# Last layer of a four-layer recurrent model: reordered step sizes, last C row, last tile sum and last gates

### What is the reference?

```python
def _selective_scan(u, dt, A, Bm, Cm, D_param):
    dA = jnp.exp(dt[..., None] * A)
    dBu = (dt * u)[..., None] * Bm[:, :, None, :]
    def step(h, inp):
        dA_t, dBu_t, C_t = inp
        h = dA_t * h + dBu_t
        y = jnp.einsum('bdn,bn->bd', h, C_t)
        return (h, y)
    ...
    return y + u * D_param
...
s = _L3_attn_ref(xn, ...)          # projections, conv, softplus step sizes, scan, y * silu(z), W_out
g = _silu(_L3_ffn_ref(xn, ...))    # top-2 experts with capacity, gelu, weighted sum
x = x + s * g
```

### Which lines change?

Four moves in the last layer. `step_sizes(1)` goes from ahead of the taps of chunk 3 to behind the first scan; GpSimd's first dBu then waits only for the first quarter; of the 32 token dispatches 16 instead of 18 go ahead of the first tile, and the slot at which TensorE takes the dispatched rows back is 15 instead of 14. The C row of the last tile is written to the decays' banks 4 and 5 once the last scan has read them. The last tile's product is not added by TensorE: VectorE adds it to y from PSUM and then gates; the two late output projections go to banks 6 and 7, with both first halves behind the loop. ScalarE makes its last four scaled identities (`experts(63)`) before, not after, the table load and the two silus.

```diff
-        XE_SLOT, UP_SLOT, UP_STEP, MIX_SLOT = 14, 18, 4, 54
-        EARLY = 18
+        XE_SLOT, UP_SLOT, UP_STEP, MIX_SLOT = 15, 18, 4, 54
+        EARLY = 16
...
+            def last_c_row():
+                pe.wait_ge(M["scan"], NTL)
+                hf, n, _ = TILES3[NTL - 1]
+                for j in range(2):
+                    t0 = hf * HALF + j * CH
+                    mm = pe.matmul(pair(2)[:, j * CH:(j + 1) * CH], sel3[:, STATE + n, :], bc_parts[:, t0:t0 + CH], start=True, stop=True)
+                mm.then_inc(M["c_ps"], 1)
...
-                return pe.matmul(ps[:, 2 + c, :], W3("W_out")[:, k * P:(k + 1) * P], chunk(sz[:, k, :], c),
+                return pe.matmul(ps[:, 4 + c, :], W3("W_out")[:, k * P:(k + 1) * P], chunk(sz[:, k, :], c),
...
-            for i, (hf, n, cb) in enumerate(TILES3):
+            for i, (hf, n, cb) in enumerate(TILES3[:NTL - 1]):
...
+                if i + 1 == NTL - 1:
+                    last_c_row()
                 pe.wait_ge(M["hc"], i + 1)
...
-                if i + 1 < NTL:
+                if i + 1 < NTL - 1:
                     c_row(*TILES3[i + 1][0:2])
...
-                if i == NTL - 3:
-                    pe.wait_ge(M["scan"], NTL)
-                    part_out(2, 0)
-
+
+            part_out(2, 0)
             part_out(3, 0)
...
                 if i == NTL - 1:
+                    experts(i)
                     act.preload_act_table_set("silu_and_others")
                     act.wait_ge(M["dbu"], NTL)
                     for c in range(NCH // 2):
                         act.wait_ge(M["g_ps_out"], c + 1)
                         act.activation(chunk(gate, c), chunk(g_raw, c), ACT.Silu).then_inc(M["g_sb"], 1)
+                    continue
                 experts(i)
...
             step_sizes(0)
-            step_sizes(1)
             taps(3, 3, 1)
...
-                dve.tensor_tensor(hc[i % 2], hst[i % 2], pair(3), ALU.mult).then_inc(M["hc"], 1)
+                dve.tensor_tensor(hc[i % 2], hst[i % 2], pair(3 if i < NTL - 1 else 2), ALU.mult).then_inc(M["hc"], 1)
...
                 scan(i)
+                if i == 0:
+                    step_sizes(1)
...
             for j in range(2):
-                dve.wait_ge(M["y"], NTL + j)
-                last = chunk(sz[:, NB - 1, :], 2 + j)
-                dve.tensor_tensor(last, last, ps[:, j, :], ALU.mult).then_inc(M["yz"], 1)
+                dve.wait_ge(M["y"], NTL - 1 + j)
+                dve.wait_ge(M["hc"], NTL)
+                last, sum_ = chunk(sz[:, NB - 1, :], 2 + j), hc[(NTL - 1) % 2][:, j * CH:(j + 1) * CH]
+                step(dve.tensor_tensor(sum_, sum_, ps[:, j, :], ALU.add))
+                dve.tensor_tensor(last, last, sum_, ALU.mult).then_inc(M["yz"], 1)
...
                 if n == 0:
-                    pool.wait_ge(M["du"], max(i // STATE + 1, NB))
+                    pool.wait_ge(M["du"], i // STATE + 1)
```

More of the change, by code:

```diff
@@ L1970, in l3_pe @@
                                    start=False, stop=True, skip_group_check=True)
-                    if i == NTL - 1:
+                    if i == NTL - 2:
                         mm.then_inc(M["y"], 1)
-                if i < NTL - 1:
+                if i < NTL - 2:
                     mm.then_inc(M["y"], 1)
@@ L2288, in l3_dve @@
                 dve.wait_ge(M["o_ps"], c + 1)
-                dve.tensor_tensor(chunk(gate, c), chunk(gate, c), ps[:, 2 + c, :], ALU.mult).then_inc(sg_done, 1)
+                dve.tensor_tensor(chunk(gate, c), chunk(gate, c), ps[:, 4 + c, :], ALU.mult).then_inc(sg_done, 1)
                 dve.wait_ge(sg_done, NCH * 3 + j + 1)
```

### Where does the old version spend its time?

One profiled execution on the slowest core, in us unless ns is written; L12 is line 12 of the kernel. 1 busy time (PEld: TensorE's weight loads), 2 busy tenths in 40 slices (PEclk: granted clock), 3 DMA queues, 4 the chain that ended last, 5 costly groups with the idle time before them and its releaser, 6 DMA issues.

```text
span 820.3 us, 13288 instructions
## 1 busy us (share of the span) xinstructions
PE 693.9 (85%) x4698; PEld 348.7 (43%) x4712; DVE 631.5 (77%) x1273; ACT 495.2 (60%) x726; POOL 438.3 (53%) x422
## 2 busy tenths in 40 slices
PE   5976988989889968879999989994777888888997
PEld 2322543444457743434444444541223444444453
DVE  3886687888447736878899724498999999899996
ACT  4892647888945537635666653578454556455473
POOL 2995207776816643221000020048999999999962
PEclk9997999999979978969999999896999999999999
DMA  7702000001171139000000000305447443545441
GB/s 241 292 0 103 4 1 1 12 28 34 34 208 44 45 106 254 2 1 2 2 2 2 3 1 1 128 26 185 155 162 259 153 166 138 197 163 179 151 170 51
DMA packets 32081, 75.98 MB, mean 93 GB/s; under 512 B 5215, under 2 KB 15656, under 8 KB 30992
## 3 DMA queue, kind: packets, MB, share of 16 engines
q1 hardware_dynamic: 27696, 67.41, 24.5%
q0 software_dynamic: 4320, 7.72, 2.8%
HBM read 59.29 MB, written 17.01 MB: 93 GB/s over the span
## 4 chain that ended last, share of the span: by engine, by line
PE 32%; DVE 31%; issue 18%; ACT 10%; POOL 3%; DMA 2%; SPq 2%; DVEq 0%; ACTq 0%; POOLq 0%
DVE band L2266 7%; DVE arena L2259 6%; PE ps L902 4%; DVE ttr_out L1056 4%; DVE xq L1056 4%; PE ps L1772 2%; PE ps L880 2%; ACT ps L2135 2%; PE ps L738 2%; ACT arena L972 1%; PE ps L1545 1%; PE ps L868 1%; PE ps L1312 1%; PE ps L232 1%; PE ps L748 1%
## 5 line engine op out<-in xcount | busy, mean ns | idle before, releaser
L2259 DVE TENSOR_TENSOR_SCAN arena<-ps,arena 128x1024 f32<-128x1024 f32 x64 | 146.6, 2291 | 18.7 <-ACT ps L2135 9.9
L972 ACT ACTIVATE arena<-ps 128x1024 f32<-128x1024 f32 x128 | 125.0, 1024 | 34.3 <-PE ps L891 25.2
L2135 ACT ACTIVATE ps<-arena,negA 128x1024 f32<-128x1024 f32 x64 | 71.5, 1118 | 102.6 <-DVE arena L2259 102.3
L1969 PE MATMUL ps<-band,w 128*128 128x512 f32 x256 | 120.1, 592 | 0.0
L2266 DVE TENSOR_TENSOR band<-arena,ps 128x1024 f32<-128x1024 f32 x64 | 76.5, 1196 | 2.3 <-PE ps L1854 2.3
L2334 POOL TENSOR_TENSOR arena<-arena,gate 128x1024 f32<-128x1024 f32 x32 | 75.5, 2365 | 4.1 <-DMA gate<-b_dram 3.2
L2334 POOL TENSOR_TENSOR arena<-arena 128x1024 f32<-128x1024 f32 x32 | 75.2, 2365 | 0.4
L1171 POOL COPY arena<-arena 128x128 f32<-128x128 f32 x32 | 8.4, 295 | 120.4 <-PE ps L902 104.6
L1854 PE MATMUL ps<-xq,sel 128*128 128x512 bf16 x115 | 36.0, 385 | 42.2 <-DVE band L2266 39.9
L902 PE MATMUL ps<-arena 128*32 128x256 f32 x1024 | 70.0, 393 | 1.0 <-ACT arena L972 1.0
L1969 PEld LDWEIGHTS ps<-band,w 128*128 128x128 f32 x256 | 48.6, 190 | 40.2 <-issue 30.6
(11 more groups left out here) (416 smaller groups left out, 1646.3 us busy)
## 6 DMA issues: line engine op xcount, KB each, us to landing
gate<-b_dram SPq DMA_DIRECT2D x32, 512.0 KB, 3.9
arena<-b_dram SPq DMA_DIRECT2D x32, 512.0 KB, 4.4
wf<-pack1f_dram SPq DMA_DIRECT2D x1, 3076.0 KB, 13.5
wf<-bias_rows SPq DMA_DIRECT2D x1, 3072.0 KB, 10.9
exp_in<-band SPq DMA_DIRECT2D x2, 1032.0 KB, 5.0
exp_out<-band SPq DMA_DIRECT2D x2, 1024.0 KB, 16.5
e_in<-band SPq DMA_DIRECT2D x2, 1024.0 KB, 20.0
arena<-e_out SPq DMA_DIRECT2D x4, 512.0 KB, 5.8
```

What stands on the lines that cost most here:

```text
L972: act.activation(probs[g % 2][:, 2 * pr:2 * pr + 2, :, :].rearrange("p h k n -> p (h k n)"), PAIRS[l][("S2", i, b)], ACT.Exp).then_inc(A[" ...
L1969: mm = pe.matmul(ps[:, j, :], ident, hc[i % 2][:, j * CH:(j + 1) * CH], start=False, stop=True, skip_group_check=True)
L2135: act.activation(dA_ps, dt3[:, cb, hf * HALF:(hf + 1) * HALF], ACT.Exp, scale=negA[:, cb * STATE + n:cb * STATE + n + 1]).then_inc(M["dA"], 1)
L2259: dve.tensor_tensor_scan(hst[i % 2], dA_ps, dbu[i % 4], 0.0, ALU.mult, ALU.add).then_inc(M["scan"], 1)
```

### How long did it take before?

| what | value |
|---|---|
| median of 3 runs | 824.84 us (820.6 to 827.43) |
| profiled execution, its own time | 822.09 us |
| span of the profiled execution | 820.3 us |
| busy: PE / DVE / ACT / POOL | 85% / 77% / 60% / 53% |
| scan, L2259 | 64 x 2291 ns; idle before it 18.7 us, of which 9.9 until ACT's decays (L2135) |
| product with C, L2266 | 64 x 1196 ns; idle before it 2.3 us, until PE's C row (L1854) |
| chain that ended last | PE 32%, DVE 31%, issue 18%, ACT 10%, POOL 3% |

### What was expected?

The prediction took VectorE, with a scan and a product per tile (2.29 + 1.20 us), as the bound in the 64 tiles. Only the end counted: 824.84 - 2.6 = 822.2 us; likeliest 822.0 us, range 818.0 to 825.8 us.

### Faster or slower?

Slower: a run takes 0.54% more time than it did.

The changed kernel took 825.83 us (median of 22 runs, 822.89 to 833.66), the kernel before 820.94 us in the same comparison (22 runs). The ratio is 1.0054, 95% interval 1.0034 to 1.0074: slower by 4.4 us (2.8 to 6.1) by this ratio; the two medians differ by 4.9 us.

The account below looks back on a forecast made before the run.

Parts of the forecast that it names:

- Front: At the first two scans: the first starts about 2.5 us earlier, the second stays at about 572.8 us; no gain.
- Middle: In the tiles: the dispatched rows' load starts about 4.6 us later, GpSimd runs some 2 us later; no loss.
- GpSimd's delay: In the tiles after the later load of the dispatched rows: GpSimd runs some 2 us later.
- The slack: In the tiles after the later load: GpSimd has about 1 us left before a scan would wait.
- End: Behind the last scan: earlier C row, first product with the gate at about 812.25 instead of 814.89 us; 2.6 us off.
- The other side: In the tiles: later dispatch holds dBu from scans, C rows behind expert matmuls; 3 to 4 us stall, 826 us.

### Why was the prediction wrong?

The prediction took 2.6 us off and gave 822.0 us as the likeliest time; the kernel became 4.4 us slower (825.83 against 820.94 us). The main cause is the number of token dispatches ahead of the first tile, 16 instead of 18: it put GpSimd 4.1 us behind, and costs 4.0 us between the second and the last scan (235.22 us against 231.22). The smaller cause is the end, 1.7 us later although VectorE finishes sooner.

- **Front: right.** It was said that the first scan would start earlier and the second not, since ScalarE's second decays hang on a chain that the change doesn't touch. The second scan starts 11.83 us behind the first step sizes, before it was 11.82. This holds only with fewer early dispatches: with 18 and slot 14 put back the second scan came at 13.04 us.
- **Middle: the step that failed most.** The prediction saw that the load of the dispatched rows would start about 4.6 us later (measured 4.4 by the common start: 61.79 us behind the first step sizes against 57.39), but had GpSimd only 2 us later, with 1 us to spare, and counted no loss. The term mis-sized is GpSimd's delay. SP issues the B row of tile 18 behind the first half of that load, and with four such loads around it, it took 6.3 us until GpSimd could use it (issued at 621.00, used at 627.33 us of the span), where the page of the kernel before has medians of 3.9 and 4.4 us for such rows. The same row took 6.3 us before too, but GpSimd was then busy, in the end with the first sum of the dispatched rows. Now GpSimd stood for 3.19 us, and that sum of 2.5 us came behind the row. So GpSimd's multiplication by the row of B (dBu) was 1.7 us late at tile 18 (68.96 us behind the first step sizes, before 67.29), close to the forecast, and 4.1 us late at tile 20 (78.51, before 74.38).
- **The slack was read at one place.** The 1 us to spare was about right for the next tiles: the dBu of tiles 20 to 23 ended 0.5 to 0.75 us ahead of their scans. It was not there later. From the end of tile 20's dBu to the end of tile 37's GpSimd took 69.5 us (69.6 before), almost without a pause: from 640 to 709 us it was busy for 65.1 of 69 us, VectorE for 59.2, with step sizes, row splits and the experts' scatters beside the dBu. And the scan of tile 37 had waited 1.51 us for GpSimd before the change already. So nearly all of the 4.1 us reached this scan (150.42 us behind the first step sizes, before 146.40). On the way it showed as waits of 1.37, 1.40 and 0.28 us at earlier scans and 1.30 us for a C row of TensorE. With 18 early dispatches again and nothing else changed the same stretch from the second to the last scan took 230.51 us and the kernel 822.98 us, so the dispatch is the cause; the later slot of the rows alone costs nothing.
- **End: right for VectorE, wrong for the program.** VectorE's last update was forecast 2.6 us earlier and came 2.5 us earlier behind the last scan's start (11.08 against 13.59 us). But the prediction took VectorE's end for the program's end. GpSimd, which updates the first half of the tokens, closes with a drain that ends 8.51 us behind its last operation. Before, this lay only 0.4 us ahead of SP's drain, which then ended the program, so without an earlier GpSimd no more than that was to be gained. The change lets ScalarE make the four scaled identities ahead of the silus that GpSimd waits for; this puts GpSimd's first update 1.2 us back (3.13 us behind the last scan's start instead of 1.93), and VectorE's new sums and products run beside its updates, so its last two operations took 1.82 and 1.60 us instead of 1.27. GpSimd's last operation ends 9.21 us behind the last scan's start instead of 7.12, its drain at 17.72, and the program at 17.95 instead of 16.24 us.
- **That the drain does it is shown two ways.** With ScalarE's order put back, VectorE ended 0.8 us later than in the changed kernel and the program 2.1 us earlier. With 18 early dispatches and slot 14 put back, the kernel took 820.23 us without GpSimd's updates and 823.94 with them; without them, VectorE's shorter tail had its share in it (1.0 us by the trace), and the span ended with SP's wait for the outputs.

The other side that the prediction named, a later dispatch that keeps dBu and the C rows back, with 3 to 4 us of stall, is what came about in the tiles (4.0 us). That its 826 us is met is luck. It started from 824.84 us, the median of 3 runs, where 22 runs gave 820.94, and it counted the end as a gain of 2.6 us; by its own terms the change costs 0.4 to 1.4 us, and it cost 4.4.

What the timings alone don't settle is the split: their intervals are 0.2 to 0.3% to either side. The split of 4.0 and 1.7 us rests on one trace of each kernel, counted from the last layer's start; each of the five sums (plus 5.7, 1.55, 1.65, 3.6 and minus 2.3 us against before) lies in the interval of its timing. The kernel with ScalarE's order back repeats the 235.22 us of the tiles, and the three variants with 18 early dispatches agree within 0.2 us.

### What carries over to other kernels?

Before moving work on a helper engine, follow its work over all the tiles that come, not its slack at the next one, and look for the place where the bottleneck already waits for it (here tile 37, 1.51 us): a delay that the helper cannot work off on the way is paid there in full. Follow each engine to the very end of the program, drains included, before a shorter tail on one engine is counted as a gain; an engine that finishes early in the busy rows may still end the program. A DMA that is queued in program order behind one that waits inherits the wait, and in the burst that follows it can land late (6.3 us here, against medians of 3.9 and 4.4). A forecast should start from a base of many runs: here 3 runs gave a median 3.9 us above that of 22.

### What did the hardware show unexpectedly?

GpSimd's closing drain ended 8.51 us behind the end of its last operation in all six traces, also where that operation lay 6.5 us ahead of the last scan's start. What sets the 8.51 us stays open. The closing drains of SP (0.01 us) and VectorE (0.73 us) are short. The Trainium skill, "VectorE: DVE Perf Modes", section "The DRAIN you can't avoid", has the drains of a program's frame at about 12 ns on all five engines; GpSimd's here took 9.8 to 13.7 us by its record, and the measurement decides.

VectorE's operations on two SBUF tiles and GpSimd's own slow one another. The second step sizes' addition took 2.35 us beside GpSimd's dBu, and the first's 1.23 us with no dBu beside it; at the end VectorE's product took 1.05 us beside GpSimd's update and 0.69 with that left out. Which of the two pays varies: a product of VectorE and an update of GpSimd that started together took 0.69 and 1.82 us in the changed kernel, and 1.81 and 1.26 us with 18 early dispatches and slot 14 put back. By contrast, the scans, which take one operand from PSUM, stayed at 2.29 us beside GpSimd throughout. The Trainium skill, "SBUF — State Buffer", section "Who interferes with whom", says that a VectorE instruction with two SBUF inputs contends with a GpSimd instruction that reads SBUF; the traces here agree.
